# Sending the inverse row sums to all partitions by DMA in an attention loop

**Profiler page.** One profiled execution on the slowest core, in us unless ns is written; L12 is line 12 of the kernel. 1 busy time (PEld: TensorE's weight loads), 2 busy tenths in 40 slices (PEclk: granted clock), 3 DMA queues, 4 the chain that ended last, 5 costly groups with the idle time before them and its releaser, 6 DMA issues. The chain is left out here.

```text
span 2993.0 us, 71194 instructions
## 1 busy us (share of the span) xinstructions
PE 2598.9 (87%) x23968; PEld 1790.7 (60%) x23968; DVE 2209.8 (74%) x4318; ACT 1853.9 (62%) x3747; POOL 1902.7 (64%) x1944
## 2 busy tenths in 40 slices
PE   7688988988989889889889898877997999999993
PEld 2356666656666566566566665653444676777772
DVE  6388988988988888889889898884775444455452
ACT  1187886887887877878778778780002444454451
POOL 5376876777777777777777777651112566666661
PEclk9889999999999999999999999888998999999996
DMA  5142122122121221221221212225414888888887
GB/s 164 32 113 80 46 76 72 45 74 66 52 72 49 71 69 44 72 76 44 72 67 52 73 48 71 73 82 189 159 55 146 195 203 198 198 190 197 176 190 225
DMA packets 188154, 312.44 MB, mean 104 GB/s; under 512 B 18560, under 2 KB 119808, under 8 KB 181312
## 3 DMA queue, kind: packets, MB, share of 16 engines
q1 hardware_dynamic: 149344, 214.31, 22.1%
q0 software_dynamic: 37632, 91.25, 15.5%
q10 hardware_dynamic: 864, 3.03, 0.3%
HBM read 357.28 MB, written 122.70 MB: 160 GB/s over the span
## 5 line engine op out<-in xcount | busy, mean ns | idle before, releaser
L907 POOL TENSOR_TENSOR a<-a,sign 128x512 f32<-128x512 f32 (+3 forms) x640 | 663.2, 1062 | 266.1 <-ACT a L792 250.4
L711 DVE SCALAR_TENSOR_TENSOR wt_lo<-p_turn,wt_hi 128x512 f16<-128x512 f32 (+3 forms) x640 | 372.9, 605 | 168.7 <-ACT wt_hi L803 165.7
L786 ACT ACTIVATE a<-p_score 128x512 f32<-128x512 f32 (+3 forms) x640 | 361.1, 564 | 121.4 <-PE p_score L538 121.2
L553 PE MATMUL p_turn<-ident_a,a 128*128 128x128 f32 x2176 | 359.0, 285 | 80.8 <-DVE wt_lo L711 64.3
L579 PE MATMUL p_z<-wt_hi,v_hi 128*128 128x128 f16 x2176 | 411.8, 228 | 14.2 <-DVE wt_lo L711 13.9
L579 PE MATMUL p_z<-wt_lo,v_hi 128*128 128x128 f16 x2176 | 411.6, 228 | 0.0
L579 PE MATMUL p_z<-wt_hi,v_lo 128*128 128x128 f16 x2176 | 410.6, 228 | 0.0
L803 ACT ACTIVATE wt_hi<-p_turn 128x512 f16<-128x512 f32 (+3 forms) x640 | 356.1, 575 | 74.4 <-PE p_turn L553 74.4
L553 PEld LDWEIGHTS p_turn<-ident_a,a 128*128 128x128 f32 x2176 | 267.6, 145 | 216.0 <-issue 108.0
L1448 POOL DMA_INDIRECT scratch_sum<-y,tok_at x160 | 253.9, 1587 | 195.8 <-ACT y L1517 121.0
L1478 PE MATMUL p_up<-xd_hi,wd 128*128 128x128 f16 x3840 | 345.1, 221 | 35.5 <-DVE xd_lo L1553 14.2
(11 more groups left out here) (184 smaller groups left out, 6839.9 us busy)
## 6 DMA issues: line engine op xcount, KB each, us to landing
wd<-scratch_wsplit SPq DMA_DIRECT2D x160, 1280.0 KB
we_in<-in_wexp SPq DMA_DIRECT2D x256, 160.0 KB, 2.5
scratch_wsplit<-we SPq DMA_DIRECT2D x256, 160.0 KB, 2.2
scratch_z<-z_half SPq DMA_DIRECT2D x64, 256.0 KB, 2.0
zs<-scratch_z SPq DMA_DIRECT2D x16, 1024.0 KB, 10.9
w_in<-in_wqkv SPq DMA_DIRECT2D x16, 768.0 KB, 4.1
sum<-scratch_sum SPq DMA_DIRECT2D x8, 1024.0 KB, 8.3
scratch_sum<-in_zero SPq DMA_DIRECT2D x18, 256.0 KB, 4.7
```

The costliest lines, as they stand in the source:

```text
L553: last = pe.transpose(p_turn[s][:, j * P:(j + 1) * P], a[i % 4][:, (b + j) * P:(b + j + 1) * P], ident[:, :])
L711: v.scalar_tensor_tensor(wt_lo[p % 2][:, b:b + m, :], p_turn[(bank_no(p) + n) % 2][:, 0:m * P].rearrange("p (j n) -> p j n", j=m), PS, wt_ ...
L786: act.activation(a[i % 4][:, c0:c0 + w], p_score[s][:, 0:w], ACT.Abs, scale=SCORE).then_inc(abs_done, 1)
L907: pool.tensor_tensor(a[i % 4][:, cols], a[i % 4][:, cols], sign[i % 4][:, cols], ALU.mult).then_inc(signed_done, 1)
```

**Timings so far.**

| what | value |
| --- | --- |
| median of three executions | 2992.46 us |
| the profiled execution's own time | 2994.87 us |
| its span | 2993.0 us |
| TensorE matmuls busy | 2598.9 us, 87% |
| VectorE busy | 2209.8 us, 74% |
| ScalarE busy | 1853.9 us, 62% |
| GpSimd busy | 1902.7 us, 64% |
| mean granted TensorE clock | 0.935 |
| first and last multiplication of z by the inverse sums | 178.9 and 2022.6 us |

**Computes.**

```python
# q, k: 2048 tokens x 16 heads x 128, after rotary embedding
scores = jnp.einsum('bqhd,bkhd->bhqk', q, k) / ATTN_SCALE
scores = jnp.where(causal[None, None], scores, jnp.zeros((), dtype=scores.dtype))
max_v = jnp.max(jnp.abs(scores), axis=-1, keepdims=True)
sgn = jnp.sign(scores)
attn_w = sgn * jnp.exp(sgn * scores - max_v)
attn = attn_w / (jnp.sum(jnp.abs(attn_w), axis=-1, keepdims=True) + 1e-06)
z = jnp.einsum('bkhd,bhqk->bqhd', v, attn)
out = jnp.einsum('bqhd,hdm->bqm', z, W_O) + b_O
```

**Modification.** The diagonal, the product with ones, and ScalarE's copy are gone. The queue of SyncE writes the 128 x 4 inverse sums to a row of 512 floats in DRAM (4 bytes at a time), one step after they are made; one step later a second DMA reads that row back to all 128 partitions. The row in DRAM and its copy in SBUF have two buffers each. VectorE multiplies z one step later than before (the scale ZS / PS moves into that instruction), and everything that follows z (its two halves and its store) moves with it; the last head gets one more step. The first products of a group no longer wait for ScalarE's copy.

```diff
@@ -307,7 +307,6 @@
         ps = lambda name, shape: ctx.enter_context(nc.psum_tensor(name, shape, F32))
         sem = lambda name: ctx.enter_context(nc.semaphore(name))
         mask16 = sb("mask16", [P, P], BF16)
-        ones = sb("ones", [P, P])
         by_cos = [sb(f"by_cos{i}", [P, 512]) for i in range(2)]
         by_sin = [sb(f"by_sin{i}", [P, 512]) for i in range(2)]
         q_hi = [sb(f"q_hi{i}", [P, T], F16) for i in range(2)]
@@ -323,8 +322,7 @@
         total = sb("total", [P, 4])
         total_eps = sb("total_eps", [P, 4])
         inv_total = sb("inv_total", [P, 4])
-        diag = sb("diag", [P, 4, P])
-        inv_row = sb("inv_row", [P, 512])
+        inv_row = [sb(f"inv_row{i}", [P, 512]) for i in range(2)]
         wt_hi = [sb(f"wt_hi{i}", [P, NT, P], F16) for i in range(2)]
         wt_lo = [sb(f"wt_lo{i}", [P, NT, P], F16) for i in range(2)]
         z = sb("z", [P, 512])
@@ -336,7 +334,6 @@
         p_proj = ps("p_proj", [P, 512])
         p_z = [ps(f"p_z{i}", [P, 512]) for i in range(2)]
 
-        consts_set = sem("b_consts_set")
         mask_done = sem("mask_done")
         w_loaded = sem("w_loaded")
         bias_scaled = sem("bias_scaled")
@@ -360,9 +357,8 @@
         total_done = sem("total_done")
         eps_added = sem("eps_added")
         inv_done = sem("inv_done")
-        diag_done = sem("diag_done")
-        inv_row_done = sem("inv_row_done")
-        inv_row_copied = sem("inv_row_copied")
+        inv_out = sem("inv_out")
+        inv_row_in = [sem(f"inv_row_in{i}") for i in range(2)]
         wt_turned = sem("wt_turned")
         wt_hi_done = sem("wt_hi_done")
         wt_split = sem("wt_split")
@@ -400,7 +396,7 @@
                 for u in range(2):
                     for i in range(NT):
                         step(pair * 2 + (1 + u), (1 + u) % 2, i, True)
-            for i in range(NT + LAG + 2):
+            for i in range(NT + LAG + 3):
                 step(H - 1, (H - 1) % 2, i, False)
 
         def lagged(h, i, by, prev):
@@ -462,6 +458,19 @@
             def load_wo(i):
                 wait(sp, wo_lo_done, i - 2)
                 sp.dma_start(wo_in[:, i % 3, :], d["wo"][:, i, :]).then_inc(wo_loaded[i % 3], 16)
+
+            def inverses_out(h, g):
+
+                sp.wait_ge(inv_done, 4 * h + g + 1)
+                sp.dma_start(d["inv"][g % 2:g % 2 + 1, :].rearrange("a (j p) -> (a p) j", p=P), inv_total[:, :],
+                             allow_slow_non_contiguous=True).then_inc(inv_out, 16)
+
+            def inverses_in(h, g):
+
+
+                sp.wait_ge(inv_out, 16 * (4 * h + g + 1))
+                sp.dma_start(inv_row[g % 2][:, :], d["inv"][g % 2:g % 2 + 1, :].to_broadcast([P, 512])).then_inc(
+                    inv_row_in[g % 2], 16)
 
             load_piece(0, 0)
             load_piece(0, 1)
@@ -485,12 +494,16 @@
                 if i == 2 and prev is not False:
 
                     load(h + 2, parity)
-                got = group_at(h, i, LAG + 2, prev)
+                got = group_at(h, i, LAG + 3, prev)
                 if got:
                     gh, _, g = got
                     sp.wait_ge(z_split, 4 * gh + g + 1)
                     rows = slice(2 * gh, 2 * gh + 2) if isinstance(gh, int) else bass.ds(gh * 2, 2)
                     sp.dma_start(d["z"][GROUPS[g]][:, rows, :], z_half[:, :, :]).then_inc(z_out, 16)
+                if got := group_at(h, i, 3, prev):
+                    inverses_out(got[0], got[2])
+                if got := group_at(h, i, 4, prev):
+                    inverses_in(got[0], got[2])
 
             heads(sp, step)
             for i in range(2):
@@ -500,8 +513,6 @@
 
         @block.tensor
         def _(pe):
-            pe.wait_ge(consts_set, 1)
-
             def project(h, parity, k, quarters):
 
                 b, what = k // 3, k % 3
@@ -554,13 +565,6 @@
                                         ident[:, :])
                 last.then_inc(wt_turned, 1)
 
-            def row_of_inverses(h, g):
-
-                pe.wait_ge(diag_done, 4 * h + g + 1)
-                wait(pe, z_read, 4 * h + g)
-                pe.matmul(p_z[(g + 1) % 2][:, :], ones[:, :], diag[:, :, :].rearrange("p j n -> p (j n)"), start=True,
-                          stop=True).then_inc(inv_row_done, 1)
-
             def values(h, parity, p, quarter):
 
                 i, q = TILES[p], p // 4
@@ -569,7 +573,6 @@
                 if quarter == 0:
                     if p % 4 == 0:
                         wait(pe, z_read, 4 * h + q - 1)
-                        wait(pe, inv_row_copied, 4 * h + q)
                     pe.wait_ge(proj_split, NPB * h + 3 * (i // 4) + 3)
                     pe.wait_ge(wt_split, NBK * h + bank_no(p + 1))
                 b0, m = banks(i)[quarter]
@@ -599,8 +602,6 @@
                 value(0)
                 value(1)
                 score(2)
-                if got := group_at(h, i, LAG, prev):
-                    row_of_inverses(got[0], got[2])
                 fill((0,))
                 flip(2)
                 score(3)
@@ -614,10 +615,8 @@
 
         @block.vector
         def _(v):
-            v.memset(ones[:, :], 1.0).then_inc(consts_set, 1)
             v.tensor_scalar(bqk[:, :, :], bqk[:, :, :], WS, None, ALU.mult).then_inc(bias_scaled, 1)
             v.wait_ge(bias_scaled, 1)
-            v.wait_ge(consts_set, 1)
 
             def w_low(n):
                 v.wait_ge(w_hi_done, n)
@@ -692,13 +691,8 @@
                 v.wait_ge(total_done, NT * h + 4 * g + 4)
                 v.tensor_scalar(total_eps[:, :], total[:, :], 1e-6, None, ALU.add).then_inc(eps_added, 1)
                 v.wait_ge(eps_added, m + 1)
+                wait(v, inv_out, 16 * m)
                 v.reciprocal(inv_total[:, :], total_eps[:, :]).then_inc(inv_done, 1)
-                v.wait_ge(inv_done, m + 1)
-                wait(v, inv_row_done, m)
-                v.scalar_tensor_tensor(diag[:, :, :],
-                                       ident[:, :].rearrange("p (a n) -> p a n", a=1).to_broadcast([P, 4, P]), ZS / PS,
-                                       inv_total[:, :].rearrange("p (j a) -> p j a", a=1).to_broadcast([P, 4, P]),
-                                       ALU.mult, ALU.mult).then_inc(diag_done, 1)
 
             def low_halves(h, p, which):
                 i = TILES[p]
@@ -715,9 +709,10 @@
             def read_z(h, g):
                 m = 4 * h + g
                 v.wait_ge(pv_done, m + 1)
-                v.wait_ge(inv_row_copied, m + 1)
+                v.wait_ge(inv_row_in[g % 2], 16 * (2 * h + g // 2 + 1))
                 wait(v, z_split, m)
-                v.tensor_tensor(z[:, :], p_z[g % 2][:, :], inv_row[:, :], ALU.mult).then_inc(z_read, 1)
+                v.scalar_tensor_tensor(z[:, :], p_z[g % 2][:, :], ZS / PS, inv_row[g % 2][:, :], ALU.mult,
+                                       ALU.mult).then_inc(z_read, 1)
 
             for k in range(NPB):
                 read_projection(0, 0, k)
@@ -728,7 +723,7 @@
                 behind = lagged(h, i, LAG, prev)
                 if got := filler_at(h, i, 1, prev):
                     read_projection(got[0], (parity + got[1]) % 2, got[2])
-                if got := group_at(h, i, LAG + 2, prev):
+                if got := group_at(h, i, LAG + 3, prev):
                     read_z(got[0], got[2])
                 if behind:
                     low_halves(behind[0], behind[2], (0,))
@@ -804,12 +799,6 @@
                                    p_turn[(bank_no(p) + n) % 2][:, 0:m * P].rearrange("p (j n) -> p j n", j=m), ACT.Copy,
                                    scale=PS).then_inc(wt_hi_done, 1)
 
-            def copy_inverses(h, g):
-                m = 4 * h + g
-                act.wait_ge(inv_row_done, m + 1)
-                wait(act, z_read, m)
-                act.activation(inv_row[:, :], p_z[(g + 1) % 2][:, :], ACT.Copy).then_inc(inv_row_copied, 1)
-
             def z_high(h, g):
                 m = 4 * h + g
                 act.wait_ge(z_read, m + 1)
@@ -833,8 +822,6 @@
 
             def step(h, parity, i, prev):
                 behind = lagged(h, i, LAG, prev)
-                if got := group_at(h, i, LAG + 1, prev):
-                    copy_inverses(got[0], got[2])
                 if i < NT:
                     abs_and_sign(h, parity, i, (0,))
                 if behind:
@@ -1690,6 +1677,7 @@
     d["out"] = nc.dram_tensor("out_h", [T, D], F32, kind="ExternalOutput").ap()
     d["h"] = nc.dram_tensor("scratch_h", [T, D], F32).ap()
     d["z"] = nc.dram_tensor("scratch_z", [NB, P, 2 * H, 512], F16).ap()
+    d["inv"] = nc.dram_tensor("scratch_inv", [2, 512], F32).ap()
     d["rows"] = nc.dram_tensor("scratch_rows", [T + P, ROW], F32).ap()
     d["wsplit"] = nc.dram_tensor("scratch_wsplit", [E, P, 2 * WCOLS], F16).ap()
     for a in range(2):
```

**Forecast.** No engine alone sets the attention phase's pace; TensorE and VectorE wait for each other. Savings of 84 and 80 us lie side by side: 80, less a fifth, about 65 us, giving 2927 us, between 2888 and 2966.

**Effect.** The kernel now needs 1.5% more time.

The changed kernel takes 3041.86 us (median of 4 runs, 3030.7 to 3050.19) against 2994.89 us for the kernel before (2988.16 to 3001.63): a ratio of 1.015, 95% interval 1.0122 to 1.0179. It is 47 us slower. The profiled execution took 3050.19 us, its span is 3048.4 us.

What follows compares the result with a forecast made beforehand.

Steps and rivals of the forecast that it cites:

- both transfers land before z is multiplied: Attention phase: both inverse transfers should land before z is multiplied, two steps after the read is issued; steps last about 7 us.
- The strongest way to the other side: Attention phase: 4-byte write outlasts a step, SyncE's in-order queue holds expert pieces; 95 us more, 3087 us; slower 0.05.
- The sum of what is removed: Attention phase, 64 groups: 84 us of TensorE, some 80 of VectorE, 38 of ScalarE; worth about 65 us.

**Why the prediction was wrong.**

The prediction said that the kernel gets 65 us faster, since less work on TensorE, VectorE and ScalarE is worth more than two small transfers of 2 KB and 256 KB. It got 47 us slower (2994.89 to 3041.86 us).

**Main cause.** The DMA that writes 128 x 4 inverse sums to DRAM as 512 adjacent pieces of 4 bytes lands 9.5 us after its issue, and loads and stores issued while it is unfinished land up to 12.3 us after their issue, where 2.2 to 2.5 us are usual. At the start of 14 of the heads all engines then stand still for 8.1 to 9.6 us. Added alone to the kernel before, with no reader, the 64 writes cost 148 us (2996.17 to 3144.62 us). In the changed kernel, the same 2 KB in pieces of 16 bytes gave back 133 us (3041.86 to 2909.19 us).

**The step that failed is that both transfers land before z is multiplied.** The prediction took their time from loads and stores of 160 to 256 KB, which land in 2.0 to 2.4 us, and set it against a mean step of about 7 us. Both numbers were wrong for this place. The shape was not in any row of before: 2 KB in 512 adjacent pieces lands later (9.5 us) than 768 KB in large ones (4.2 us). What the write does to transfers behind it was counted at nothing. And the mean step hides three in a row of 4.0, 4.0 and 1.9 us at each start of a head, where the last group of the previous head is written, read back and multiplied; 9.5 to 12 us for the write and then 3.1 to 5.2 us for the read do not fit in. Elsewhere in a head the other nine steps are shorter than before (76.7 us in place of 81.2).

**The strongest way to the other side** was named: the 4-byte write takes longer than a step, and ScalarE waits for the expert pieces, 2.5 us a group, 3087 us. The mechanism is right, and so is its size, 2.5 us a group: with both DMAs left out the kernel is 161 us faster (3041.86 to 2880.38 us), over 64 groups. Its 3087 us came out as 3042 mostly because what the change removes is worth more than the 65 us that it took off. Its cause was half right: SyncE's queue in order is not what holds the loads. The load on which ScalarE waits had been issued before SyncE began to wait, and with the write moved to ScalarE's queue the wait for the expert pieces stayed at 182.8 us (181.5 with the change, 41.2 before) and the kernel took 3085.66 us. The mistake was the chance given to it, 0.05, for a transfer shape that no row had measured.

**The sum of what is removed** was too small: 65 us were predicted and 117 us measured, with both DMAs left out and z multiplied by a constant row (2880.38 against 2997.57 us). The prediction took the savings of TensorE, VectorE and ScalarE (84, 80 and 38 us) as lying side by side, counted 80 and cut a fifth. A head became 8.0 us shorter, 2.0 us a group, more than the 1.3 us of TensorE or the 1.25 us of VectorE alone. Either the savings add up in part, or the granted clock, which rose from 0.935 to 0.953, gave the rest. How the 117 us divide was not measured.

**Whether z's wait or the held loads cost the time.** In all they are equally long (180.1 and 181.5 us). At the start of a head the held load ends first: ScalarE goes on at 1122.98 us, VectorE with z at 1125.23, and it is 2.2 to 3.0 us later at the other such places too. So in the changed kernel z's wait ends last. It is not needed for the loss: with z multiplied one step later it is gone, the wait for the expert pieces is 208.8 us, and the kernel takes 3080.02 us. Whether z's wait alone would cost as much was not tried. With 16-byte pieces both shrink (81.4 and 76.4 us), and 29 us over the kernel without DMAs remain, 1.8 us a head (111.4 against 109.6), in the same step.

**What the slow landing is.** The packets are over long before the landing: the DMA engines' share is 0 from 1116 to 1122 us, and the signals of the write and of the load behind it come at 1121.8 and 1123 us. Adjacent pieces of 4 bytes land after 9.5 us, the same pieces 512 bytes apart after 3.1 us. Adjacent pieces of 16 bytes land after 3.0 us. So neither 512 pieces of 4 bytes alone nor adjacent pieces alone are slow; the write was slow where both came together. Why it was, no run shows: the trace has the landing and not what the memory does. That the write holds other transfers is shown: behind a write from ScalarE's queue, a load of SyncE's queue landed after 11.0 us. By what means it holds them was not shown. Issuing the write from a second engine did not help: the kernel became 44 us slower than the change.

**What to carry to other kernels.**

Before a small DMA replaces work of an engine, ask how many pieces it has, how long they are and whether they lie next to each other: its cost is its landing, and the landing of everything issued behind it, not its bytes (here 2 KB landed after 9.5 us, and what was issued behind it up to 12.3 us after its issue). Compare that with the shortest run of steps it can fall into (here 4.0, 4.0 and 1.9 us), not with the mean step (about 7 us). If the data has to change its layout on the way, let the write be contiguous per partition (it landed in 3.0 us here, the kernel took 2909.19 us) or the pieces lie apart (3.1 us, 2908.61 us). Neither of the two runs is a finished kernel: the first divides z by other queries' sums, the second multiplies it with a constant row. What a reader costs that puts the order right again was not measured.

**What the runs showed of the hardware.**

- 2 KB from 128 partitions to DRAM: 512 adjacent pieces of 4 bytes land after 9.5 us (median), 512 pieces of 4 bytes at a distance of 512 bytes after 3.1 us, 128 adjacent pieces of 16 bytes after 3.0 us. The DMA engines are hardly busy meanwhile: their share is 0.18 between 1113 and 1122 us, and 0 from 1116 to 1122.
- While adjacent 4-byte writes were unfinished, later transfers landed late, of another queue too (11.0 and 11.6 us after issue where 2.5 and 2.2 us are usual). At one start of a head, loads issued 0.5 and 1.0 us ahead of such a write landed in 4.0 and 4.3 us; of 42 expert loads issued 0.6 to 0.7 us ahead of one, 15 took over 6 us.
- Behind a standstill of 9 us TensorE's granted clock was low (trace of the changed kernel): 1.00 from 1108 to 1113 us, 0.50 from 1122 to 1126 us, when work came back, and 1.00 again from 1130 to 1134. What this costs was not measured.
